# Cross attention in a Perceiver layer: the 257th key as a column of the scores, another order of the first loads, a weight split in pieces

### What does this kernel compute?

```python
x = x + xattn(layernorm(x), ctx_2048, mask)
# xattn: scores = einsum('bsd,bmd->bsm', h, ctx) / sqrt(1024), masked keys at -1e30
#        out = softmax(scores) @ ctx,  zero where no key of the batch is valid
x = x + attn(layernorm(x), Wq, Wk, Wv, Wo)      # causal, 16 heads
x = x + ffn(layernorm(x), w_gate, w_up, w_down) # silu(gate) * up, 4096 hidden
```

### What was edited?

**The 257th key in the scores.** The ring `cT` gets 258 places per row, of which the keys' transposes fill 256. GpSimd copies the 257th key's features for the tile's four batches into place 256, one copy for each j (`ext_columns`), and the score products run over 257 columns. `extra` is gone; mask, scores and probabilities have 257 columns; one exponential is left. VectorE spreads the last probability into 3 x 32 columns, by a product with a 0/1 pattern `whose` that GpSimd prepares, for the unchanged readout. Copies to `cT` write two rows of 256.

**Loads and start.** SyncE asks first for the four batches of half 0, then x, then half 1, each batch of the first tile with its own semaphore. ScalarE asks for `ext` and the mask after its part of context (0, 0). TensorE begins with context (0, 0) and (0, 1) and turns x then. On VectorE two things go from the first tile into the loop's first turn: the reduction `valid` and the low part of `ext`.

**The weight.** The first `w_lo` is formed in four operations of 128 x 512.

```diff
-        cT = [sb(a, f"cT{i}", [P, BT, 2, MB]) for i in range(RING)]
+        cT = [sb(a, f"cT{i}", [P, BT, 2, MB + 2]) for i in range(RING)]
...
-            for t in range(RING):
+            for b in range(BT):
+                context(0, 0, b).then_inc(first_full[0][b], 16)
+            sync.dma_start(x[:, 0, :], x_in[:, 0, :]).then_inc(x_full[0], 16)
+            for b in range(BT):
+                context(0, 1, b).then_inc(first_full[1][b], 16)
+            for t in range(1, RING):
                 tile(t)
...
+            def ext_columns(t, j):
+                c = t * KP + j
+                if c == 0:
+                    pool.wait_ge(ext_t_full, 16)
+                pool.wait_ge(c_psum, c * BT + 1)
+                pool.tensor_copy(cT[c % RING][:, :, :, MB],
+                                 extT[:, 2 * j:2 * j + 2, t * BT:(t + 1) * BT].rearrange("p e b -> p b e"))\
+                    .then_inc(ext_column, 1)
...
             for t in range(NT):
+                if t + 1 < NT:
+                    for j in range(3):
+                        ext_columns(t + 1, j)
                 if t + 2 < NT:
                     next_scale(t + 2)
-                if t == NT - 1:
-                    weights(0, 0, 0)
-                scales(1, t)
+                if t + 1 < NT:
+                    scales(1, t)
+                    ext_columns(t + 1, 3)
+                else:
+                    pool.wait_ge(hi_done, 1)
+                    for part in range(4):
+                        cols = slice(part * HALF, (part + 1) * HALF)
+                        ins = pool.tensor_tensor(w_lo[0][:, cols], raw[0][:, cols],
+                                                 w_hi[0][:, cols].bitcast(F32), ALU.subtract)
+                    ins.then_inc(split_done[0], 1)
+                    scales(1, t)
...
-                act.activation(prob[:, MC:].rearrange("p (e b) -> p e b", b=B),
-                               sc_sb[:, MB:MC].unsqueeze(1).broadcast_to([P, 2, B]), ACT.Exp,
-                               bias=neg_top[:, 0:1])
-                act.activation(prob[:, 0:MC], sc_sb[:, :], ACT.Exp, bias=neg_top[:, 0:1],
+                act.activation(prob[:, :], sc_sb[:, :], ACT.Exp, bias=neg_top[:, 0:1],
                                accum_out=total[:, 0:1]).then_inc(exp_done, 1)
...
-                        mm = pe.matmul(ps[q, SC, 0:MB], xt[:, k, q], cT[c % RING][:, b, e, :],
+                        mm = pe.matmul(ps[q, SC, 0:M], xt[:, k, q], cT[c % RING][:, b, e, 0:M],
                                        start=(k == 0), stop=(k == KD - 1))
...
-            for j in range(3):
-                context(0, j)
-            extra(0)
+            context(0, 2)
...
+                dve.tensor_scalar(prob_ext[:, :, :], whose[:, at:at + B].unsqueeze(1).broadcast_to([P, 3, B]),
+                                  prob[:, MB:M], None, ALU.mult).then_inc(spread, 1)
```

More of the change, by code:

```diff
@@ L94, in build @@
         extT = sb(a, "extT", [P, KD, B])
-        mask = sb(a, "mask", [P, NT, MC], U8)
+        mask = sb(a, "mask", [P, NT, M], U8)
+        whose = sb(a, "whose", [P, 2 * B - BT])
         valid = sb(a, "valid", [P, NT, 1])
-        fill = sb(a, "fill", [P, MC])
-        sc_sb = sb(a, "sc_sb", [P, MC])
-        prob = sb(a, "prob", [P, MC + 2 * B])
+        fill = sb(a, "fill", [P, M])
+        sc_sb = sb(a, "sc_sb", [P, M])
+        prob = sb(a, "prob", [P, M])
+        prob_ext = sb(a, "prob_ext", [P, 3, B])
         neg_top = sb(a, "neg_top", [P, 1])
@@ L163, in build @@
         ctx_full = [[sem(f"ctx_full{i}_{h}") for h in range(2)] for i in range(RING)]
+        first_full = [[sem(f"first_full{h}_{b}") for b in range(BT)] for h in range(2)]
+        whose_done = sem("whose_done")
+        ext_column = sem("ext_column")
+        spread = sem("spread")
         mask_full = sem("mask_full")
@@ L607, in pair_split @@
                 weights(n % 4, g + n // 4, n % 2)
+            context(0, 0)
+            for i in range(3):
+                act.dma_start(xn[1][i * B:(i + 1) * B, :], ext_in).then_inc(ext_full, 16)
+            act.dma_start(mask[:, :, :], mask_in).then_inc(mask_full, 16)
+            context(0, 1)
             next_turned(0)
-            context(0, 0)
-            context(0, 1)
+            context(0, 2)
             act.wait_ge(ext_full, 3 * 16)
             act.activation(ext[:, :], xn[1][0:3 * B, :], ACT.Copy).then_inc(ext_hi_done, 1)
-            context(0, 2)
             context(0, 3)
@@ L1335, in row_lo @@
                                   token_tile(xT_hi, t).bitcast(F32), ALU.subtract).then_inc(xt_ready, 1)
+            context(0, 0)
             next_stats(0)
             next_normalise(0)
+            context(0, 1)
             next_turned(0)
-            context(0, 0)
             next_stats(1)
-            context(0, 1)
             next_normalise(1)
-            dve.wait_ge(ext_hi_done, 1)
-            low = slice(2 * B, 3 * B)
-            dve.tensor_tensor(ext[low, :], xn[1][low, :], ext[low, :].bitcast(F32), ALU.subtract)\
-                .then_inc(ext_done, 1)
             context(0, 2)
+            context(0, 3)
             dve.wait_ge(mask_full, 16)
-            noted(dve.tensor_reduce(valid[:, :, 0], mask[:, :, :], AX.X, ALU.max))
             fills(0)
-            context(0, 3)
             for t in range(NT - 1):
@@ L1355, in _ @@
                 next_turned(t + 1)
+                if t == 0:
+                    noted(dve.tensor_reduce(valid[:, :, 0], mask[:, :, :], AX.X, ALU.max))
+                    noted_wait()
                 context(t + 1, 0)
+                if t == 0:
+                    dve.wait_ge(ext_hi_done, 1)
+                    low = slice(2 * B, 3 * B)
+                    dve.tensor_tensor(ext[low, :], xn[1][low, :], ext[low, :].bitcast(F32), ALU.subtract)\
+                        .then_inc(ext_done, 1)
                 sums(t)
@@ L1705 @@
         "blocks": np.ascontiguousarray(np.stack(blocks)),
-        "mask": np.ascontiguousarray(by_token.reshape(NT, P, MC).transpose(1, 0, 2)),
+        "mask": np.ascontiguousarray(by_token.reshape(NT, P, M).transpose(1, 0, 2)),
         "ext": np.ascontiguousarray(ctx[:, MB]),
```

75 lines of the change are left out of this document (39 added, 36 removed).

### What does the profiler show before the change?

How to read it: one execution, slowest core, us unless ns; L and a number is a source line. 1 busy time by engine, 2 the same in 40 slices (tenths; PEclk the granted TensorE clock), 3 DMA queues, 4 the chain that set the end, 5 groups by cost and what they waited for, 6 DMA issues and landing times.

```text
span 1582.9 us, 23577 instructions
## 1 busy us (share of the span) xinstructions
PE 1525.8 (96%) x8204; PEld 1243.6 (79%) x8204; DVE 794.6 (50%) x1249; ACT 530.1 (33%) x1093; POOL 851.7 (54%) x658
## 2 busy tenths in 40 slices
PE   6999899999999999989999999999999999999998
PEld 5676688888888887778778778778778778778776
DVE  5666516235154177676256256256256256246346
ACT  3334423222122233333343333343343343343342
POOL 0000320211211302187897897797797797797795
PEclk9999999999999999999999999999999999999999
DMA  9663220110100100011111111211111111121112
GB/s 371 249 246 141 108 79 1 53 53 26 53 26 26 54 1 20 8 47 47 60 53 46 60 53 46 60 53 46 60 54 46 60 60 45 54 65 41 53 60 106
DMA packets 41798, 110.42 MB, mean 70 GB/s; under 512 B 4672, under 2 KB 4800, under 8 KB 39328
## 3 DMA queue, kind: packets, MB, share of 16 engines
q1 hardware_dynamic: 41328, 109.07, 19.9%
q10 hardware_dynamic: 432, 0.82, 0.2%
HBM read 105.68 MB, written 4.19 MB: 69 GB/s over the span
## 4 chain that ended last, share of the span: by engine, by line
PE 60%; POOL 19%; issue 9%; DVE 6%; ACT 4%; DMA 1%; POOLq 0%; SPq 0%; ACTq 0%; DVEq 0%
PE ps L1202 26%; POOL b_lo L485 10%; PE ps L834 8%; PE ps L836 7%; PE ps L835 7%; POOL s_sum L494 5%; PE ps L865 3%; POOL b_lo L490 2%; PE ps L912 2%; ACT b_hi L739 2%; POOL hid L547 2%; PE ps L888 2%; PE ps L1040 1%; PE ps L840 1%; ACT att_p L669 1%
## 5 line engine op out<-in xcount | busy, mean ns | idle before, releaser
L485 POOL TENSOR_TENSOR b_lo<-blk,b_hi 128x512 fp32r<-128x512 f32 x180 | 239.0, 1336 | 75.7 <-ACT b_hi L739 75.7
L454 POOL TENSOR_TENSOR w_lo<-raw,w_hi 128x2048 fp32r<-128x2048 f32 x18 | 83.5, 4641 | 325.7 <-ACT w_hi L604 325.7
L1606 DVE TENSOR_TENSOR x<-ps,x 128x1024 f32<-128x1024 f32 x210 | 242.2, 1211 | 0.0
L1202 PE MATMUL ps<-xT_hi,b_hi 128*128 128x512 f32 x480 | 188.8, 393 | 2.2 <-DVE x L1509 2.2
L1202 PE MATMUL ps<-xT_lo,b_hi 128*128 128x512 f32 x480 | 187.1, 390 | 0.0
L1202 PE MATMUL ps<-xT_hi,b_lo 128*128 128x512 f32 x480 | 186.8, 389 | 0.0
L1580 DVE TENSOR_TENSOR hid<-ps,kept 128x512 f32<-128x512 f32 x60 | 41.5, 692 | 252.0 <-PE ps L1202 174.9
L1222 PE MATMUL ps<-b_hi,b_hi 128*128 128x512 f32 x420 | 166.4, 396 | 0.0
L1222 PE MATMUL ps<-b_lo,b_hi 128*128 128x512 f32 x420 | 163.8, 390 | 0.0
L1222 PE MATMUL ps<-b_hi,b_lo 128*128 128x512 f32 x420 | 163.6, 390 | 0.0
L485 POOL TENSOR_TENSOR b_lo<-s_sum,b_hi 128x512 fp32r<-128x512 f32 x105 | 138.2, 1316 | 30.5 <-ACT b_hi L739 30.5
(11 more groups left out here) (167 smaller groups left out, 3263.9 us busy)
## 6 DMA issues: line engine op xcount, KB each, us to landing
blk<-in_blocks SPq DMA_DIRECT2D x180, 256.0 KB, 2.6
ctx<-in_ctx SPq DMA_DIRECT2D x64, 512.0 KB, 9.7
raw<-in_w SPq DMA_DIRECT2D x19, 1024.0 KB, 4.8
x<-in_x SPq DMA_DIRECT2D x8, 512.0 KB, 4.1
out<-x SPq DMA_DIRECT2D x16, 256.0 KB, 2.6
xn<-in_ext ACTq DMA_DIRECT2D x3, 128.0 KB, 7.8
mask<-in_mask ACTq DMA_DIRECT2D x1, 288.0 KB, 6.5
extT<-in_ext_t ACTq DMA_DIRECT2D x1, 128.0 KB, 4.5
```

The source lines that it names most:

```text
L454: pool.tensor_tensor(w_lo[wslot][:, :], raw[slot][:, :], w_hi[wslot][:, :].bitcast(F32), ALU.subtract).then_inc(split_done[slot], 1)
L485: pool.tensor_tensor(b_lo[slot][:, :], src[:, :], b_hi[slot][:, :].bitcast(F32), ALU.subtract).then_inc(block_lo, 1)
L1202: mm = pe.matmul(ps[:, bank, :], stat[a], moving[b], start=first and m == 0, stop=(s == 3 and m == 2), skip_group_check=True)
L1606: dve.tensor_tensor(part, ps[:, bank:bank + 2, :], part, ALU.add).then_inc(down_added, 1)
```

### How fast was the old version?

| what | value |
|---|---|
| median of three timed runs | 1587.67 us (1585.09 to 1589.56) |
| the profiled execution | 1584.72 us |
| its span, first to last instruction | 1582.9 us, granted TensorE clock 0.996 |
| PE busy | 1525.8 us, 96% of the span |
| PEld / POOL / DVE / ACT busy | 1243.6 / 851.7 / 794.6 / 530.1 us |
| moved by DMA | 110.42 MB |
| chain that ended last, by engine | PE 60%, POOL 19%, issue 9%, DVE 6%, ACT 4%, DMA 1% |

### Faster or slower?

The edit saved 1.1% of the run time.

| what | before | after |
|---|---|---|
| median | 1586.49 us (1585.09 to 1589.56) | 1570.52 us (1567.63 to 1571.3) |
| the profiled execution, its span | 1584.72 us, 1582.9 us | 1570.96 us, 1569.2 us |
| granted TensorE clock, whole span | 0.996 | 0.995 |
| second tile's x turned | 30.41 us | 28.41 us |
| a turn of the tile loop | 18.73 us | 16.99 us |

The ratio is 0.9893 (95% interval 0.9873 to 0.9914): 15.97 us less, where 16.0 us were forecast. The trace of the changed kernel must be read in two steps, since at the end of the first stage it is 15.2 us ahead and at the end of the span only 13.7 us.

What follows compares the result with a forecast made beforehand. The prediction took TensorE alone to bound the first stage's tile loop, 18.73 us a tile. Terms 12.0 - 0.1 - 0.7 + 1.8 + 3.0 = 16.0 us gave a forecast of 1571 us, range 1565 to 1578 us.

Steps and rivals of the forecast that it cites:

- second tile's turn: End of the first tile: with the new load order TensorE turns the second tile's x 3.8 us sooner.
- first turn, moved steps: Loop's first turn: `valid` and `ext` delay VectorE's copy for (1, 0) and the spread, giving back 2.0 us once.
- loop, seven turns: Tile loop: the key's own product goes, 7 x 1.71 = 12.0 us, less 0.1 and 0.7 us.
- end of the stage: Last tile: four weight pieces let VectorE's mask addition in at a seam; 3.0 us gained, with 0 and 5 as ends.
- behind it: From the first weight product on, only line numbers and addresses change, so time there is carried over unchanged.
- the reserve of 0.8 us: Loop: 0.1 us for 257 columns, 0.7 us over seven turns for GpSimd's column and VectorE's copies together.
- Rivals A and B: Loop: 257 columns cost like 512, 1602 us, 3 in 100; GpSimd's column or VectorE becomes the bound, 1576 us, 13 in 100.
- the next tile begins at 26.6 instead of 30.41 us: First tile: copies end at 25.4 us, two last products (2 x 1.03) at 26.6 us; 3.8 us less.
- rival D's first half: Start gains nothing net because TensorE stays at the low clock through its interrupted first tile; rival: 1573 to 1575 us, 13 in 100.
- the 1.8 us I took: The new start's net gain: 3.8 us at the second tile less 2.0 us given back in the first turn.
- My reason for D: Start: today's long first transposes, 0.18 us apiece against 0.12 in the loop, were taken as a sign of low clock.
- 2 us for the term: Last tile: by the skill's rule the normalisation of tile 4 meets a weight piece, making the gain 2 rather than 3 us.

Runs made afterwards that it cites:

- after_again: The changed kernel measured again with no edit: ratio 0.9894 to the kernel before, median 1568.53 us.
- valid_early: Changed kernel with the reduction `valid` right behind the first tile's fill instead of in the loop's first turn: 0.9871, median 1566.97 us.
- ext_early: Changed kernel with the low part of `ext` in VectorE's wait for the second x instead of in the first turn: 1569.9 us, one execution.
- both_early: Changed kernel with `valid` behind the first fill and the low part of `ext` in the wait for the second x: median 1567.17 us.
- after_third: The changed kernel measured a third time with no edit: ratio 0.9883 to the kernel before, median 1568.70 us.
- one_piece: Changed kernel with the first low part of the weight in one operation again: 0.9914, median 1570.94 us.
- column_alone: Kernel before with only the 257th key's column; loads, start and weight as before: 0.9919, median 1572.21 us.
- pieces_alone: Kernel before with only the first low part of the weight in four pieces: 0.9982, median 1582.14 us.
- x1_valid: valid_early with the second tile's x asked for right behind x of the first: median 1567.62 us.
- copies_first: Changed kernel with VectorE's copies for context (0, 2) ahead of its wait for the second x: 0.9869, median 1565.52 us.

### Why was the prediction right?

Set against its own sum, from the traces (in us; a positive term is a gain):

| term | forecast | after | after_again |
|---|---|---|---|
| second tile's turn | 3.8 | 2.0 | 4.0 |
| first turn, moved steps | -2.0 | -2.0 | -2.0 |
| loop, seven turns | 11.2 | 12.1 | 12.1 |
| end of the stage | 3.0 | 3.2 | 1.5 |
| sum at the first weight product | 16.0 | 15.2 | 15.6 |
| behind it | 0 | -1.5 | 0.4 |

**`extra` and the loop.** Seven turns became 1.73 us shorter each (12.1 us; the first turn with its give-back taken out). The 12.0 us of the key's product came off, and the reserve of 0.8 us for the width, the column and VectorE wasn't needed: 257 columns add 0.01 us to a piece of 1.86, GpSimd's copy takes 0.20 us and is in time, and VectorE's copies end 0.05 us before they would hold TensorE. Rivals A and B fall, B by little.

**The moved steps.** The give-back is 2.0 us as forecast, at the two places the prediction named: a wait for the copy for (1, 0), then one for the spread. valid_early, ext_early and both_early took it apart into about 1 + 1 us.

**The start is the term that was mis-sized.** The step "the next tile begins at 26.6 instead of 30.41 us" counted the last products at the full clock. after_again did it (26.38 us); after and after_third did not (28.41 and 28.34 us). In the clock's bad case the start gains nothing net, which is rival D's first half: TensorE at the low clock, though not in the interrupted transposes, as I wrote, but after the pause in front of the transposes that wait for the copies of (0, 2). I had the order that makes that pause in front of me, with VectorE's statistics and normalisation ahead of these copies, and only asked when the copies end, not how long TensorE stands still for them. By the medians (one_piece against column_alone) the start is worth 1.3 us of the 1.8 us I took, a difference that is within the noise of those two. My reason for D was also misread: from 14 to 18 us, in the long first transposes of the kernel before, the granted clock is 1.00 in the earlier trace rows. What makes those transposes take 0.18 us apiece no run here shows.

**The end.** 3.2 us against 3.0. The mechanism is shown by one_piece and pieces_alone. VectorE's addition is let in at the first seam although the pieces have no wait between them: 1.10 us, begun 0.46 us after the first piece. The maximum behind it takes 0.42 us beside the running pieces, as it does away from them, and the normalisation of tile 4 meets a piece and takes 1.00 us instead of 0.80 us. The Trainium skill, "SBUF — State Buffer", section "Who interferes with whom", says that a `tensor_reduce` never contends with GpSimd and a `tensor_scalar` in a two-port mode does; the trace agrees in both points. But my conclusion from that rule, 2 us for the term, came out wrong, since 0.2 us is all that the meeting cost. TensorE's pause became 2.7 us shorter (2.34 us), inside the 1.6 to 2.8 us of the prediction, and in after it then turned tile 4 at the full clock, 1.09 us instead of 1.97 us. The shorter pause doesn't ensure that: in x1_valid the same 2.34 us are followed by a slow turn.

```profile
155.96 1.86 PE L879 MATMUL ps<-ident,xn 128*128 128x128 f32 x8 [2.34 <-DVE xn L1369]
```

In after_again the clock fell at the same place as in after but stayed low longer (0.50 in every stretch from 157 to 163 us, where after is back at 0.81 from 161 to 163 us), and this took half the term. The last readout's 16 first products (L947) in the chain of after:

```profile
160.86 2.34 PE ps L947 x16
```

and of after_again:

```profile
158.85 3.64 PE ps L947 x16
```

**Behind the stage.** "I carry the rest over unchanged" is right for the 509 us up to the feed-forward loop and for the 850 us behind its first turn. The 1.4 us in between are the clock's, come and go with executions of the same program, and were in no term.

So a total that was nearly met hides two misses that cancel: about 0.9 us too little for the loop, and too much for the places where TensorE waits and then runs. That 15.97 us came out against 16.0 us is luck to that degree: the executions of the kernel before lie between 1585.09 and 1589.56 us there, and the medians measured beside after_again and after_third give 16.5 and 16.8 us.

### What carries over to other kernels?

Where the chain is one engine alone, the work taken off it is paid in full as long as the next engine's chain still fits; work out that chain to a tenth of a us before cutting more. In front of a wait for a transfer put whatever the engine can already do, above all copies that free another engine's next step: in copies_first that one move was worth 1.1 to 3.1 us by the traces and 3.2 us by the medians, more than the whole new start (1.3 us by the medians, not clear of the noise). And cost a step after a pause of the matrix engine with two values, one for each of its clocks, and keep both in the range.

### What did the runs show of the hardware?

The granted clock of TensorE after a pause of 1.6 to 2.0 us isn't settled by the pause. Kernel before, 1.91 us: 1.00 for what follows. Changed kernel at the same place, 1.96 us: 0.54. First tile, 1.64 us: 1.00; 1.72 us: down to 0.50. Last tile, 2.34 us each time: eight transposes in 1.09 us in after and in 1.86 us in x1_valid. At the low level 32 scores take 3.5 to 3.6 us instead of 2.0 us. What tips it these runs don't show. Four executions of the changed kernel measured together spread by about 3 us (1567.72 to 1570.58 us), which is the size of these stretches.

An fp32 product with 257 columns costs what one with 256 does (1.87 and 1.86 us for 32). An operation of GpSimd cut into four pieces without any wait between them (5.61 us for 4 x 512 columns, 4.52 us for 2048 at once) still lets VectorE's waiting addition in at its first seam. GpSimd is 1.1 us longer at it. That isn't the price of the cut alone: the pieces take 1.27 to 1.72 us, and four of the shortest would be 5.1 us; the rest falls together with VectorE's addition and normalisation.
